# Five instruction streams in another order, in a kernel of two attention layers and two token mixers

## The chip, the core and the metric

The program runs on one core of a Trainium2 chip. Five engines work side by side, each through its own list of instructions and each strictly in that list's order: PE (matrix multiplication; its weight loads are shown apart as PEld), DVE (vector), ACT (scalar functions), POOL (general purpose) and SP, which only issues DMA transfers. They meet at semaphores. The metric is the device time of one execution in microseconds (us); less is better. Before the change the median of 3 runs is 1289.68 us (1289.52 to 1290.12).

## The reference

The input is 8 batch elements of 512 tokens by 128 features. Four blocks follow one another, each with a residual sum and a layer norm around it (`x = _layernorm(x + block(x))`):

```
A  L0_attn  rmsnorm; q, k, v, beta; EMA scan of v; delta-rule scan over 512 steps:
            S += beta * (v - S k) k^T,  o = S q;  then Wo and a gated MLP
B  L0_ffn   rmsnorm; per token a 16 x 16 softmax over heads; Wo; 8 experts mixed by a softmax gate
C  L1_attn  gated linear attention over 512 steps: state = g * state + k v^T, out = q state; Wo; layernorm
D  L1_ffn   layernorm; q, k, v; 8-head softmax attention over 512 tokens; output projection
```

Batch elements are independent; within one, A, B, C and D need each other's results in that order.

## The kernel before

**Streams.** Each block is one stream of work, and each engine has a generator `stream_a` to `stream_d` that emits its share of the block for one batch element, cut into steps by `yield`. I write A2.19 for step 19 (from 0) of stream A on batch element 2, always with the engine it belongs to. On PE an element has 37 steps of A, 17 of B, 17 of C and 78 of D. `S` is the one-time preparation of weights, in two steps.

**What sets the order.** `pipeline(engine, order, ...)` walks a string of letters, one per engine (`PE_ORDER`, `ACT_ORDER`, `DVE_ORDER`, `POOL_ORDER`); each letter emits the next step of that stream. SP has `SP_ORDER`: L loads the next batch element into `x_in` (L451), K writes the split q and k of stream D to DRAM and reads them back restacked (L465, L469), O stores an output (L456). Nothing is decided while the program runs: a step whose inputs are late holds every later step of its engine. The strings interleave up to four batch elements: while D works on element 0, C is on 1, B on 2 and A on 3.

**Chunks.** The scans of A and C run over four chunks of 128 tokens. A inverts four triangular matrices by doubling (PE A.6 to A.19, each pair answered by masked copies at L999), then goes chunk by chunk through resid, delta and state (PE A.20 to A.30), and ends in the gated MLP (A.33 to A.36). C builds its decayed attention matrix in eight levels (PE C.5 to C.12; DVE L1185 to L1189 and L999), then state and output (C.13 to C.16); two layer norms follow on DVE, POOL and ACT, and the second gives `xn`, the input of D.

**Stream B.** DVE adds the biases of q, k, v (L1078); POOL forms the products for scores (L603) and for values (L613); DVE sums them (L1085, L1101). PE B.5 to B.8 project and turn the result; PE B.8 to B.15 multiply by the experts, two at a time.

**Stream D.** PE D.0 turns `xn` and may start only when the norm statistics of the previous element's output are done (`ln_mv5`, DVE L988 of D.35), because they share the PSUM tensor `psD`. D.1 multiplies by qwT, kwT and vwT. q and k are split into three bf16 parts: ACT copies (`qk_raw`, `qk_part`), POOL subtracts (L658, then L663), and K carries the parts through DRAM. D.2 to D.33 are 32 score products, each answered by a row maximum on DVE (L1237), with three PSUM banks in turn. D.34 to D.41 bring the maxima into q's stack; D.42 to D.74 recompute the scores transposed, ACT takes the exponential (L688) and PE multiplies by v; D.75 to D.77 turn and project the output. The stretch between D.1 and D.2 I call the hole of an element: D waits there for K.

**Start.** PE waits for the first weights, then follows its string. `turn_weights` (S) waits for all other weights (`w_others`; the last is `experts`), turns five matrices (L1295, L1297) and later multiplies by `Wup`. On DVE `lay_out_weights` does the same preparation (L918 to L970).

Of the kernel before, what the change touches and what calls it, by code (L numbers as in the profile page):

```python
# [46 lines left out]
PE_ORDER = (
    "SAAAAASAAAAAAAAAAAAAAAAAAAAAAAAAAAAAAAAABABBABABAAAAAAAAAAAAAAAABABAAAAAAABAABABABABBBBBABAACCACCCCC"
    "ABCABBABABCCAACAAAAAACAACAAAAACACBABACAACABAABABAAAABABBDBBDABBAACCADDDCCDDDCDDDCDDDDADDBDABDDDADBAD"
    "DDBCDDDDDADDADDACDDDAABDADDDCDDDCADDADDDCADDADDDDDCADDDADDCADDADDCDDCDDADCADDCADDDABDABADAADABABABAD"  # L50
    "AADABBBBBBABAACDDDCADDDCCDDDCDDDDDDDDADDBDADDDBADDDACBDDBDDDDAACADDDBAADDDCDDADDDDADDACDDDDDADDACDDA"
    "DDADDCDDADCADDDDCADDDADDADDACDABCADBACADACBABAABABABABBBDBBDAACCACACCCDDDDDDDDDDABCADDDBADDDABBDCDDD"
    "BDDDDDDDDDDDADAADDDDDDDDAADDCADDDDADCADDDDADDADDCADDADDCADDADDCADDDADDDADDCDACADACADACBDABDAAAAABABB"
    "DBBDABBABBABADDDCDDCDDDDDDCDDDCDDDADCDDADDDCDDADDBDABBDDDADAACDDDADDDCDDBBDDCDDADDACDDDDADDCADDADDDA"
    "DDDDADDADDADDCADDADDCDADACDACAACADCADABBAAAAAABBDBDABABBABBABBDDDDDDDDDDDDADDADDDADDDCADDCDDCDDBDCDB"
    "DDADADCACDDDBDDBCBDADCDADDADDCADDADDDCADDADDDDCADDADDCADDADDCADDDADDDDACDADCADADACABCADBDAAAAABABBDB"
    "BDABBABBABADDDCDDCDDDDCDDCDDDBDCDDBDCDDBCDDDCDDDCDDBCDDDDCDDDBDDCDDDDDDDDCDDDDDDCDDCDDDDDCDDDCDDDDDD"
    "DDDDDDDDDBDBDBBBBBBBDDDBBDDBDDDDDDDDCDDCDDDCDDDCDDDCDDDDDDDDCDDDDCDDDDCDDDDCDDDCDDDCDDDCDDDDDCDDDCDD"
    "CDDDCDDDCDDDDDDDDDDDDDDDDDDDDDDDDDDDDDDDDDDDDDDDDDDDDDDDDDDDDDDDDDDDDDDDDDDDDDDDDDDDDDDDDDDDDD"
)  # L60
ACT_ORDER = (
    "ASAAAAAAAAAAAAAAAAAAAAAAAAAAAABABABAAAAAABAABAAABABAABABABABBAAAAAABACCCCAABABABAAAAABAAABAAABABAACB"
    "ABCBABCABAACADADDADDABACCCCAABABABAAAAAAAADDDADDDDDBDDADDBDDDADDDDDDDADDDDDADDBDDCDDBDDADCDDDDDABCAD"
    "BBBACDADBADDDADAAABACCCCAABABABAAAAAAAADDDADDDDDBDDBDDADDDDDDDADDDDADDDBDDDADBDDDDADDDDDDDACBDABCBBA"
    "DBCAAACDADDABADDCCACCAABABABAAAAAAAADDDDDDDBDADDDDBDDADDDDDADDDDADDBDDADDBDDADDDDDDDDCADDCABDBACBAAB"
    "DABCDADDADDAABCAACBCACBAAAABAAAAADDDDDDDDDDDDADDDDBDDADDBDDADDDDDDDADDDDADDBDDADDDBDCACADBACBADABABC"
    "DABDDADDAAAAAAAABABCACBCBACAAADDDDDDDDADDBDDADDBDDDADDDDDDADDDDADDBDDADDDBDDDDCADDDACBDABCBAABDABCDA"
    "DDADDAABCACBCBCBDDDDDDDDDDBDDDDDDBDDDCDDDDDDDCDDDDDDDDDDDBDDDCDBDCBDDBDDBDDBBBCCCCDDDDDDDDDDDDDDDDDD"
    "DDDDDDDDDDDCDDDDDCDDDDDDDCDCDDDDDDDDDDDDDDDDDDDDDDDDDDDDDDDDDDDDDDDDDDDDDDDDD"
)  # L70
DVE_ORDER = (
    "AASASSAAAAAAAAAAAAAAAAAAABBAABBBABABBABABABABABBBABAABAAAAAABBBBBABBBBBBAACACCCCBBAABBCBACBABBABABCA"
    "BCABABBBACBACABAACAABCABABBBABBBBDBBAACADDDDDDCDDDDDDDCDDDBDDDADADDDDDADDDDDDDCDACBABBBCABCABBBCABCA"
    "BCBACBBBABACDABACADABAABBBDABBBBBBBAADDDCADDDDDDDDDDDDDDDDDCDDDBAADDDDDDDDADCDBCBABBABABBCBACBACBACB"
    "CABBBACABDACABADACBABABBCBABBBBBBDAACACDDDDDDDCDDDCDDDBAADDDDBDDDDDDDDDDADDDDDBDBBACABACBBBABCABCABC"
    "ABBBACABACADACABDAACABBBBBBDBBABBABADDDDDDDDDDDDDDDDDDDDCCDDDDDAAADDDDDDDCDABCABCBBCBACBABBBABCABCAB"
    "CABBABACADBACADABACABBBDBBABBABBABDDDDDDDDDDDBDDDDDDDADDADDDDDACDDDDDDDCDBACBBCBABCABCABBBCABCABCABC"
    "ABABBACABDACABDAACABBBBBBDBBABBABADDDDDDDCDDDDDDDDCDDCDDDCDDDCDDBCDDDDDDDCDBCBBBCBCBBBCBCBBCDBBBBDBD"
    "BBBBBBBBDDBBDDDBDDDDDDDDDDDDDCDDDDDDDDDDDDDDCDCCCCCCCCCCDCDDDDDDDDDDDDDDDDDDDDDDDDDDDDDDDDDDDDD"
)  # L80
# [1523 lines left out]
```

## Time and profile before

| | |
|---|---|
| median of 3 runs | 1289.68 us |
| profiled execution | 1292.91 us, span of its trace 1291.2 us |
| PE / PEld busy | 949.1 / 640.9 us (74% / 50%) |
| DVE busy | 846.9 us (66%) |
| ACT / POOL busy | 531.5 / 601.5 us (41% / 47%) |
| mean granted PE clock | 0.857 of full speed |
| chain that ended last, by engine | PE 39%, DVE 26%, ACT 9%, DMA 8%, issue 7%, POOL 6%, SPq 4% |

The table gives averages over stages that differ: a start in which A works almost alone, a long middle in which all four streams overlap, and an end in which D is alone. What a change in an order is worth is read at the places where one engine waits for another.

### The profile page before, as it was taken

What the parts mean: (1) busy time and instruction counts of PE and PEld (TensorE: products, weight loads), DVE (VectorE), ACT (ScalarE), POOL (GpSimd) and SP (SyncE); (2) the same over time, 40 slices, a digit from 0 to 9 for tenths busy, and PEclk for the clock granted to TensorE, in tenths of its full rate; (3) what the DMA queues carried; (4) which work ended last, traced back from release to release, by engine and by line L of the source; (5) the groups of instructions that cost most, each with busy time, mean ns of one, the idle gap of its engine ahead of it and who ended that gap; (6) DMA issues with size and microseconds to landing.
All of it is one profiled execution on the core that took longest, in us unless ns stands there. A gap on an engine that the chain in (4) does not pass through costs nothing.

```text
span 1291.2 us, 15594 instructions
## 1 busy us (share of the span) xinstructions
PE 949.1 (74%) x5256; PEld 640.9 (50%) x5289; DVE 846.9 (66%) x1831; ACT 531.5 (41%) x1386; POOL 601.5 (47%) x669
## 2 busy tenths in 40 slices
...
GB/s 91 1 1 8 1 1 9 1 1 37 46 1 1 39 51 1 1 9 79 3 1 1 85 6 1 2 81 10 1 2 66 16 1 9 73 1 1 82 0 9
DMA packets 32320, 26.75 MB, mean 21 GB/s; under 512 B 5040, under 2 KB 30192, under 8 KB 32240
## 3 DMA queue, kind: packets, MB, share of 16 engines
...
## 4 chain that ended last, share of the span: by engine, by line
PE 39%; DVE 26%; ACT 9%; DMA 8%; issue 7%; POOL 6%; SPq 4%; DVEq 0%; another core or an unknown queue 0%; ACTq 0%; POOLq 0%
PE psA L1277 14%; PE psD L1277 12%; PE psC L1277 7%; DVE neg_max L1237 6%; DMA k_stack<-parts 5%; PE psB L1277 3%; SPq L469 3%; DVE attn_tok L1101 2%; DVE score L1085 2%; DVE decay L1189 2%; DVE space_c L1187 2%; POOL prod L603 2%; DVE space_a L999 2%; DMA parts<-qk_part 2%; ACT space_d L688 1%
## 5 line engine op out<-in xcount | busy, mean ns | idle before, releaser
L603 POOL TENSOR_TENSOR prod<-qkv 128x512 f32<-128x512 f32 x128 | 169.9, 1360 | 98.7 <-DVE qkv L1078 85.7
L1237 DVE TENSOR_REDUCE neg_max<-psD 128x1 f32<-128x512 f32 x256 | 157.4, 683 | 82.9 <-PE psD L1277 82.8
L613 POOL TENSOR_TENSOR prod<-score,qkv 128x512 f32<-128x512 f32 x128 | 162.1, 1304 | 69.7 <-ACT score L688 69.6
L1277 PE MATMUL psD<-k_stack,q_stack 96*128 96x512 bf16 x256 | 105.6, 469 | 89.7 <-DMA k_stack<-parts 75.2
L688 ACT ACTIVATE space_d<-psD 128x512 f32<-128x512 f32 x256 | 142.3, 596 | 69.3 <-PE psD L1277 59.0
L550 POOL TENSOR_TENSOR var_eps<-mv,eps_ln 128x4 f32<-128x4 f32 x32 | 6.5, 202 | 272.9 <-DVE mv L988 272.9
L1277 PE MATMUL psC<-space_c 128*128 128x128 f32 x608 | 94.1, 297 | 43.3 <-DVE g_attnT L999 37.4
L1277 PEld LDWEIGHTS psC<-space_c 128*128 128x128 f32 x608 | 83.6, 206 | 57.7 <-DVE decay L1189 43.1
L1277 PE MATMUL psA<-space_a 128*128 128x128 f32 x576 | 88.5, 309 | 27.8 <-DVE space_a L999 24.5
L1277 PEld LDWEIGHTS psD<-k_stack,q_stack 96*128 96x128 bf16 x256 | 26.3, 107 | 161.1 <-DMA k_stack<-parts 77.4
L1277 PEld LDWEIGHTS psA<-space_a 128*128 128x128 f32 x576 | 81.1, 219 | 34.6 <-DVE space_a L999 15.0
L1277 PE MATMUL psD<-q_stack,k_stack 128*128 128x512 bf16 x223 | 76.8, 387 | 20.7 <-ACT space_d L688 14.2
L1277 PE MATMUL psB<-experts,hTB 128*128 128x256 f32 x256 | 78.2, 446 | 2.8 <-DVE acc L1151 1.7
L1151 DVE SCALAR_TENSOR_TENSOR acc<-psB,mix,acc 128x128 f32<-128x128 f32 x256 | 70.2, 344 | 14.6 <-PE psB L1277 13.5
L1085 DVE TENSOR_REDUCE score<-prod 128x256 f32<-128x2048 f32 x32 | 72.7, 2273 | 2.6 <-POOL prod L603 2.6
L688 ACT ACTIVATE q_stack<-psD 32x512 bf16<-32x512 f32 x64 | 33.4, 582 | 99.4 <-PE psD L1277 99.3
L1101 DVE TENSOR_REDUCE attn_tok<-prod 128x128 f32<-128x2048 f32 x32 | 72.2, 2256 | 0.5 <-POOL prod L613 0.5
L1277 PE MATMUL psD<-space_d,v_aug 128*32 128x512 f32 x512 | 66.7, 603 | 1.2 <-issue 0.3
L688 ACT ACTIVATE join_p<-psA 128x256 f32<-128x256 f32 x48 | 18.6, 388 | 115.6 <-PE psA L1277 115.3
L1277 PEld LDWEIGHTS psD<-q_stack,k_stack 128*128 128x128 bf16 x256 | 23.2, 99 | 82.2 <-ACT space_d L688 76.2
L1277 PEld LDWEIGHTS psB<-experts,hTB 128*128 128x128 f32 x256 | 52.7, 223 | 18.9 <-DVE acc L1151 9.8
L688 ACT ACTIVATE space_a<-psA 128x512 f32<-128x512 f32 x56 | 33.4, 600 | 68.7 <-PE psA L1277 62.6
...
## 6 DMA issues: line engine op xcount, KB each, us to landing
...
```

Source lines behind the costliest of these rows:

```text
L469: sp.dma_start(to[n * HD2:(n + 1) * HD2, :, :], parts_dram[i, :, part, :].rearrange("(h d) t -> d h t", d=HD2)).then_inc(stacked.sem, 16)
L603: last = gp.tensor_tensor(prod_qk(j)[:, some], q[:, some], k[:, some], ALU.mult)
L613: last = gp.tensor_tensor(prod_pv(j)[:, some], p[:, some], v[:, some], ALU.mult)
L688: return nc.scalar.activation(out, in_, func, **more)
L999: return ve.copy_predicated(half_columns(out, l, h), mask, half_columns(source, l, h))
L1085: ve.tensor_reduce(score[:, j], prod_qk(j), AX.X, ALU.add).then_inc(dve_b.sem, dve_b.inc())
L1101: ve.tensor_reduce(attn_tok[:, j], prod_pv(j), AX.X, ALU.add).then_inc(pv_used.sem, 1)
L1151: ve.scalar_tensor_tensor(out=acc[:, j, :], in0=psB[:, n % 2, (2 * i + e) * D:(2 * i + e + 1) * D], scalar=mix[:, j, first + e:first + e + ...
L1187: ve.tensor_tensor(pairs(flat_k, m)[:, :, 0, :], pairs(flat_k, m)[:, :, 0, :], blocks[:, :, 1, :].broadcast_to([P, many, m]), ALU.mult)
L1189: ve.tensor_tensor(decay[n][:, :], blocks[:, :, 0, 0], blocks[:, :, 1, 0], ALU.mult).then_inc(decayed.sem, 1)
L1237: ve.tensor_reduce(neg_max[:, j, h:h + 1], bank(psD, n % 3), AX.X, ALU.max, negate=True).then_inc(max_done.sem, 1)
L1277: return pe.matmul(out, lhsT, rhs, start=start, stop=stop)
```

## The change

Only the five strings are replaced; every function, wait and buffer stays, and each letter occurs as often as before. The first line of PE's string and SP's string show the form of it:

```
 PE_ORDER = (
-    "SAAAAASAAAAAAAAAAAAAAAAAAAAAAAAAAAAAAAAABABBABABAAAAAAAAAAAAAAAABABAAAAAAABAABABABABBBBBABAACCACCCCC"
+    "AAAASASAAAAAAAAAAAAAAAAAAAAAAAAAAAAAAAAABABBABABAAAAAAAAAAAAAAAABAABAAAAAABAABABABABBBBBABAACCACCCCC"
...
 SP_ORDER = (
-    "LLLKOLKOLKOLKOLKOKOKOKO"
+    "LLKLOLKOKLOKLOKLOKOKOKO"
```

PE, from its first instruction on. Before:

```order
L1295 MATMUL psC<-ident,w_L_ffn_Wdown 64x128
L1297 MATMUL psD<-ident,w_L_ffn_q_w 128x128
L1297 MATMUL psD<-ident,w_L_ffn_k_w 128x128
L1297 MATMUL psD<-ident,w_L_ffn_v_w 128x128
L1297 MATMUL psD<-ident,w_L_ffn_o_w 128x128
L1282 MATMUL psA<-ident,xsA 128x128 x4
L1277 MATMUL psA<-w_L_attn_Wk,hTA 128x128 x4
L1277 MATMUL psA<-hTA,w_L_attn_Wv 128x512
L1277 MATMUL psA<-w_L_attn_beta_w,hTA 128x1 x4
L1277 MATMUL psA<-hTA,w_L_attn_Wq 128x512
L1282 MATMUL psA<-ident,kn 128x128 x4
```

PE from its first instruction on, after the change:

```order
L1282 MATMUL psA<-ident,xsA 128x128 x4
L1277 MATMUL psA<-w_L_attn_Wk,hTA 128x128 x4
L1277 MATMUL psA<-hTA,w_L_attn_Wv 128x512
L1277 MATMUL psA<-w_L_attn_beta_w,hTA 128x1 x4
L1277 MATMUL psA<-hTA,w_L_attn_Wq 128x512
L1295 MATMUL psC<-ident,w_L_ffn_Wdown 64x128
L1297 MATMUL psD<-ident,w_L_ffn_q_w 128x128
L1297 MATMUL psD<-ident,w_L_ffn_k_w 128x128
L1297 MATMUL psD<-ident,w_L_ffn_v_w 128x128
L1297 MATMUL psD<-ident,w_L_ffn_o_w 128x128
L1282 MATMUL psA<-ident,kn 128x128 x4
```

The first four steps of A on element 0 (A0.0 to A0.3) now stand ahead of S, which waits for the other weights.

PE, where stream D starts on element 0 (`psD<-ident,xn` is D0.0, the rows with `xnT` are D0.1, `experts,hTB` is B1, `space_a`, `delta`, `state`, `resid` are A2). Before:

```order
L1277 MATMUL psB<-experts,hTB 128x256 x2
L1277 MATMUL psA<-w_L_attn_Wo,space_a 128x128 x4
L1277 MATMUL psB<-experts,hTB 128x256 x4
L1282 MATMUL psD<-ident,xn 128x128 x4
L1277 MATMUL psB<-experts,hTB 128x256 x4
L1277 MATMUL psD<-xnT,qwT 128x128 x4
L1277 MATMUL psD<-xnT,kwT 128x128 x4
L1277 MATMUL psD<-vwT,xnT 128x128 x4
L1282 MATMUL psA<-ident,xsA 128x128 x4
L1277 MATMUL psB<-experts,hTB 128x256 x2
```

PE at the same place, after the change:

```order
L1277 MATMUL psA<-space_a,join_p 128x128 x4
L1277 MATMUL psA<-ident,space_a 128x128
L1282 MATMUL psD<-ident,xn 128x128 x4
L1277 MATMUL psA<-resid,space_a 128x128
L1277 MATMUL psA<-delta,kn 128x128
L1277 MATMUL psA<-ident,space_a 128x128
L1277 MATMUL psA<-state,space_a 128x128
L1277 MATMUL psD<-xnT,qwT 128x128 x4
L1277 MATMUL psD<-xnT,kwT 128x128 x4
L1277 MATMUL psD<-vwT,xnT 128x128 x4
```

D0.0 now follows A2.20 instead of A2.32 and B1.12; all of B1.7 to B1.15 and A2.24 to A2.34 stand between D0.1 and D0.2, where B1.15, A2.33 to A2.36, C1.0 and C1.1 stood. C0.7 to C0.16 now stand ahead of A2.12 on PE (before, C0.16 stood behind A2.23), and on DVE C0.12 stands ahead of A2.9 and B1.17 (before, behind A2.15 and B1.17).

POOL, where q and k of element 2 are split (L658 and L663 are D2.0 to D2.3, L630 and L631 are C3.0, L579 to L545 are A4.3). Before:

```order
L555 TENSOR_TENSOR ln_rstd<-var_eps,minus_half 128x4
L558 TENSOR_TENSOR ln_shift<-neg_mean,ln_rstd 128x4
L658 TENSOR_TENSOR space_d<-space_d,qk_part 128x512 x2
L630 TENSOR_TENSOR x4bo<-x,r_L_attn_bo 128x512
L631 TENSOR_TENSOR x4beta<-x,r_L_attn_beta 128x512
L663 TENSOR_TENSOR qk_part<-space_d,qk_part 128x512 x2
```

POOL at the same place, after the change:

```order
L622 TENSOR_TENSOR acc<-x 128x512
L543 TENSOR_TENSOR ms_eps<-ms,eps_rms 128x4
L545 TENSOR_TENSOR rstd<-ms_eps,minus_half 128x4
L658 TENSOR_TENSOR space_d<-space_d,qk_part 128x512 x2
L663 TENSOR_TENSOR qk_part<-space_d,qk_part 128x512 x2
L579 TENSOR_TENSOR xx<-x_in,x 128x512
```

The four splits of element 2 now stand together; before, C3.0 stood between them. A4.3, behind them now, stood ahead of them. For element 1 it was A3.3 that stood between D1.2 and D1.3, and now the four follow one another but for B2.11 after the first. For elements 2, 3 and 4 `xn` moves ahead too: on PE C1.16 now stands after D0.49, C2.16 after D1.54, C3.16 after D2.54 and C4.16 after D3.60 (before: after D0.71, D1.77, D2.75 and D3.76).

Two places move the other way on PE. Between D3.0 and D3.2 there now stand A5.20 to A5.35 and B4.5 to B4.15, with A5.19 just ahead of D3.0 (before: A5.33 to A5.36 and B4.10 to B4.15). And C5.12 to C5.16, which stood between D4.64 and D4.76, now stand behind D4.77, with A7.22 to A7.32 and B6.5 to B6.13 between D4.77 and D5.0; behind D5.1 and ahead of D5.2 now stand A7.33 to A7.36, C6.0 to C6.8 and B7.0 to B7.3.

## Rows read from the trace of the kernel before

**Rows 1.** The page: busy us, share of the span and instructions of each engine.

```profile
PE 949.1 (74%) x5256; PEld 640.9 (50%) x5289; DVE 846.9 (66%) x1831; ACT 531.5 (41%) x1386; POOL 601.5 (47%) x669
```

**Rows 2.** The waits: us in total, times, longest us.

```profile
PE psD L1277 <- DMA k_stack<-parts: 75.2, 8, 20.5
```

**Rows 3.** Busy time by stretch: five holes, five stretches of D, both together.

```profile
core 0: us, PE busy (x) PEld busy (x) DVE busy (x) ACT busy (x) POOL busy (x), PEclk, DMA share, GB/s
436.90:467.50 30.60, 20.96 (x96) 14.70 (x95) 15.14 (x50) 11.72 (x30) 13.39 (x15) 0.89 0.51 90
584.50:615.60 31.10, 21.01 (x87) 12.91 (x86) 9.98 (x33) 19.42 (x54) 18.70 (x24) 0.77 0.51 84
717.20:745.60 28.40, 18.22 (x81) 13.15 (x82) 14.52 (x53) 10.34 (x22) 15.01 (x19) 0.87 0.57 93
...
sum 146.00, PE 96.78 PEld 67.95 DVE 68.05 ACT 62.94 POOL 71.17; mean PE 19.36 PEld 13.59 DVE 13.61 ACT 12.59 POOL 14.23
...
467.50:584.50 117.00, 99.72 (x607) 71.02 (x612) 100.56 (x204) 55.56 (x151) 60.69 (x65) 0.91 0.01 3
...
745.60:846.80 101.20, 88.24 (x571) 61.75 (x577) 88.53 (x168) 56.71 (x154) 58.18 (x59) 0.94 0.02 5
...
sum 524.90, PE 453.93 PEld 315.31 DVE 455.85 ACT 265.31 POOL 287.87; mean PE 90.79 PEld 63.06 DVE 91.17 ACT 53.06 POOL 57.57
...
335.30:1006.20 670.90, 550.71 (x3269) 383.26 (x3294) 523.90 (x1124) 328.25 (x863) 359.04 (x383) 0.90 0.12 22
```

**Rows 4.** Timeline of the start: start us, us, engine, instruction [idle before, releaser].

```profile
17.59 1.28 ACT L688 ACTIVATE xsA<-x_in,rstd 128x128 f32<-128x128 f32 x4 [4.56 <-POOL rstd L545]
...
32.43 0.39 PE L1295 MATMUL psC<-ident,w_L_ffn_Wdown 128*64 128x128 f32 x1 [32.43 <-DMA experts<-in_L_ffn_We]
...
33.47 1.06 PE L1282 MATMUL psA<-ident,xsA 128*128 128x128 f32 x4
...
42.13 0.20 DVE L918 TENSOR_SCALAR w_L_ffn_Wg<-w_L_ffn_Wg,c_L_ffn_gamma 128x8 f32<-128x8 f32 x1
...
44.36 0.15 DVE L1017 TENSOR_TENSOR kb_scale<-rstd,neg_beta 128x4 f32<-128x4 f32 x1
...
47.56 1.12 PE L1282 MATMUL psA<-ident,kb 128*128 128x128 f32 x4
```

**Rows 5.** Timelines of POOL and PE where D starts on element 0.

```profile
275.38 4.93 POOL L613 TENSOR_TENSOR prod<-score,qkv 128x512 f32<-128x512 f32 x4 [0.98 <-ACT score L688]
...
293.31 0.20 POOL L550 TENSOR_TENSOR var_eps<-mv,eps_ln 128x4 f32<-128x4 f32 x1 [2.56 <-DVE mv L988]
...
307.77 0.60 PE L1282 MATMUL psD<-ident,xn 128*128 128x128 f32 x4
...
335.33 1.46 PE L1277 MATMUL psD<-k_stack,q_stack 96*128 96x512 bf16 x3 [7.72 <-DMA k_stack<-parts]
```

**Rows 6.** Timelines of DVE, PE and POOL around D1.0 and D2.0.

```profile
569.92 0.38 DVE L988 BATCH_NORM_AGGREGATE mv<-bn 128x2 f32<-128x6 f32 x4
...
584.53 0.65 PE L1282 MATMUL psD<-ident,xn 128*128 128x128 f32 x4
...
446.40 1.27 POOL L579 TENSOR_TENSOR xx<-x_in,x 128x512 f32<-128x512 f32 x1
...
594.36 1.26 POOL L630 TENSOR_TENSOR x4bo<-x,r_L_attn_bo 128x512 f32<-128x512 f32 x1 [1.71 <-ACT x L688]
```

**Rows 7.** Timeline of PE: A2.19 and A2.35.

```profile
282.88 1.16 PE L1277 MATMUL psA<-space_a,join_p 128*128 128x128 f32 x8
...
321.25 1.12 PE L1277 MATMUL psA<-hTA,w_L_attn_w_gate 128*128 128x512 f32 x2 [1.73 <-DVE space_a L1067]
```

**Rows 8.** Timeline of PE: C5.12, D4.77 and D5.0.

```profile
946.76 1.05 PE L1277 MATMUL psC<-space_c 128*128 128x128 f32 x8
...
964.86 1.35 PE L1277 MATMUL psD<-owT,xnT 128*128 128x128 f32 x8
...
978.82 0.66 PE L1282 MATMUL psD<-ident,xn 128*128 128x128 f32 x4 [0.67 <-ACT xn L688]
```

More of the change, by code:

```diff
@@ L47 @@
 PE_ORDER = (
-    "SAAAAASAAAAAAAAAAAAAAAAAAAAAAAAAAAAAAAAABABBABABAAAAAAAAAAAAAAAABABAAAAAAABAABABABABBBBBABAACCACCCCC"
[L49 to L57, printed above, removed]
@@ L58 @@
-    "DDDDDDDDDBDBDBBBBBBBDDDBBDDBDDDDDDDDCDDCDDDCDDDCDDDCDDDDDDDDCDDDDCDDDDCDDDDCDDDCDDDCDDDCDDDDDCDDDCDD"
+    "AAAASASAAAAAAAAAAAAAAAAAAAAAAAAAAAAAAAAABABBABABAAAAAAAAAAAAAAAABAABAAAAAABAABABABABBBBBABAACCACCCCC"
+    "ACBACBABACBBCCACAAAACACACACAAAABABAAAADAAADABAABAABABAABBABBBBAADDDCDDCDACDDCDACDDDDDDDDDDDDDDDADCAC"
+    "DADCABDDCABDCDADBABCAACADCDDABDDDADDCACDDADDADDCDDACDADDADDDDADDADDADDADDADDDADDDDDDADAADAAADDAADABB"
+    "DABABABBABBBBBBDDDADDACDDCADDCDDCDDCADCDDDCDDDACDDDCDBADCBACDDDDDDDACABBCADDDBDDDCDDACDDADDADDADDDAD"
@@ new lines @@
+    "DACDDCADDADDDADDDADDADDDDDDADDADDADAAADADABABADADABBBBABABBABBABDDDDDDDDDDDDCDACDDDCACBACADDCADDCDDD"
+    "CDDDACDDDBCDDDCACBDDDACDDDADDBBDDADDCDDCDDDDADDCDCDDADDDADDDADDDDDADDDADDDDADADADADAAAABADABAAAAAABA"
+    "BBBBABABBABBDDDDADDDCDCDDCDDDDCDDDCDDCDADCACDADCDDACDDDCDDDBCADBACABBDDDABDDDADDADDADDADDDADDDACDDDC"
+    "DDADDADDCACADDDADDDADDADDADDDDADADADAABDABAAADABABBBABABBABBABDDDDDDDDDDDCDDDDCDDDDCDDCDDCDDCDDDCADD"
+    "ACDDACABBDDDCADDADDBDBDDCDDBADDDDDDADDADDDDACADDADDDADDADDDADDDADDADDADAAADADCAABCABACACACABBABAABAB"
@@ L59 @@
+    "BBDBBBDAACACACCCCCBCBBCBDDDDDDDDDBDDDDDDDDDDDDDDDDDCDDDCDDDCCDDDDDDDDDDCDDCDDDDDDCDDDCDDDDDDDDDDDDDD"
+    "DDDDDDDDDBDBDBBBBBBBBBBDDDDCDDCDDCDDCDDCDDDDDDDDDDDDDDDDDDDDCCDDDDCDDDDCDDDDCDDDDDDCDDDCDDDDDCDDDDCD"
     "CDDDCDDDCDDDDDDDDDDDDDDDDDDDDDDDDDDDDDDDDDDDDDDDDDDDDDDDDDDDDDDDDDDDDDDDDDDDDDDDDDDDDDDDDDDDDD"
```

34 lines of the change are left out of this document (17 added, 17 removed).

## The prediction

> **What bounds the kernel now.** I read the busy shares first: PE is the busiest engine and still idle for a quarter of the span [rows 1], so no engine's total sets the time, and an order can matter. Next the list of waits: PE's longest wait in stream D is for the restacked k, 75.2 us over eight elements [rows 2]. Then the span cut at D's own marks. Stream D runs on one element after the other almost without a break: D0.0 starts at 307.77 [rows 5], D2.0 at 584.53 [rows 6], D5.0 at 978.82 [rows 8]. So the time is the start up to D0.0, then eight passages of D. A passage has two parts. In the hole (from the turn of `xn` to the first score) D waits for its splits and for K, and A, B and C may use the engines; in the three holes shown singly PE is busy 18.2 to 21.0 of 28.4 to 31.1 us, in all five 96.78 of 146.00, 66% [rows 3]. In the stretch (from the first score to the next turn) D shares PE and DVE with the others: 453.93 of 524.90 us of PE, 86%, and DVE 455.85, 87% [rows 3]. The reader is to see that work in a hole is nearly free and work in a stretch lengthens the passage.
>
> **The change part by part.** No instruction is added or removed; each part is a wait that goes or comes. I make the sum against the profiled execution, 1292.9 us (span 1291.2), which lies 3.2 us above the median of the runs shown.
>
> (a) The start. PE does nothing until the last weight lands at 32.43, because S stands first; A0's turn follows at 33.47, and DVE reaches its own preparation at 42.13 and `kb_scale` at 44.36 [rows 4]. Now A0.0 to A0.3 go ahead. Their input, the scaled x, is ready at 17.59 + 1.28 = 18.9; from the turn to the preparation the old chain took 42.13 - 33.47 = 8.7 us, so it ends at 27.5, below 32.43. The preparation then starts at 32.43 instead of 42.13, and `kb_scale` and the turn of kb (47.56) follow at the same distance. Saved: 42.13 - 32.43 = 9.7 us, all of it on the path, since A0 runs alone here. No cost beside it: what PE turns for S at 32.43 is not waited for until DVE has done the first half of its preparation. **a = -9.7**.
>
> (b) The entry of D. D0.0 needs C0's two norms. In the trace POOL ends the last product of B1 at 275.38 + 4.93 = 280.31, idles, and starts C0's first norm at 293.31, because C0's last levels queued behind B1 and A2 on DVE; D0.0 follows 14.5 us later at 307.77 and the first score 27.6 us after that, at 335.33, with PE idle for the last 7.72 [rows 5]. Now C0 runs ahead of them, and its norm can follow B1's products at once. These products move by a (9.7 earlier) and back by what C0.5 to C0.8 put ahead of B1's q, k, v: I estimate 5 us, between 0 and 13 (the whole idle time of POOL). So the norm comes at 280.3 - 9.7 + 5 = 275.6, D0.0 at 290.1 and the first score at 317.7, that is 17.7 earlier, 8.0 of it new. What PE must have done before that score, A2 up to A2.34, was done by 321.25 [rows 7], with a by 311.6: it fits into the hole. **b = -8.0**, between -13 and 0.
>
> (c) `xn` of the next elements. D2.0 started at 584.53, though the norm that frees its PSUM was done at 569.92 + 0.38 = 570.3 [rows 6]: it waited 14 us for C2, whose C2.16 stood at the end of D1 and now stands in its middle. So did D3.0 and D4.0 for less. The stretch of D1 is the long one, 117.0 us, against (524.9 - 117.0) / 4 = 102.0 in the mean of the other four [rows 3]. I take it down to that: **c = -15.0**, and nothing for the others, though C3 and C4 move ahead too, because their PE and DVE are full. The lower end: PE has 550.71 us of work between D0's first score and D5's, in 670.90 us [rows 3]; at the 86.5% of the stretches that is 636.7, so -34.2. The upper end is 0: the work that stood in the wait must go somewhere.
>
> (d) Inside the holes. A3.3 on POOL held up the split of element 1 from 446.40, C3.0 that of element 2 from 594.36 [rows 6]; these two holes are 30.6 and 31.1 us, the next 28.4 [rows 3]. Without them: -4.9. Against it, D3.2 now stands behind A5.20 to A5.35, and A5.19 just ahead of D3.0. For A2 the steps from A2.19 to A2.35 ran from 282.88 to 321.25, 38.4 us [rows 7], 10 more than the hole of 28.4. But A5.19 to A5.32 leave the stretch before it, which is shorter by some of that; I count half of the 10. **d = 0**, between -4.9 and +10.
>
> (e) D5. C5.12 started at 946.76 and D5.0 at 978.82, 32.1 us later; D4.77 was done at 964.86 + 1.35 = 966.2 [rows 8]. Now C5.12 comes behind D4.77, so D5.0 can be late to 966.2 + 32.1 = 998.3, 19.5 us later. Against that, D4's end loses these steps, and D5's hole takes C6.0 to C6.8 out of D5's stretch: from 946.76 to 964.86 D4 needed 18.1 us for its last thirteen steps amid C5, A7 and B6, and half of it is a fair guess for them with less between; the same may come back in D5. **e = +5**, between -8 and +19.5.
>
> SP's new order costs nothing that I can see: the load of x for A3 stands behind K of element 0, but A3.0 on PE only behind D0.25; those for A5 to A7 stand behind K too, and their first PE steps behind D2.14, D3.21 and D4.29, each at least twelve scores after the data of K.
>
> Sum: -9.7 - 8.0 - 15.0 + 0 + 5 = -27.7; 1292.9 - 27.7 = 1265.2 profiled, less 3.2: **1262 us**.
>
> **Rivals.**
>
> 1. Only the start counts. DVE is as full as PE in the stretches (87%), so C cannot come sooner without making A and B later, and D2's wait is only moved. Then a and b remain: 1292.9 - 17.7 = 1275.2, less 3.2, 1272; with b at 0, 1280. For it speaks that the work per passage is the same; against it the 14 us in which D2 waited for one stream.
>
> 2. Slower. PE's order now holds D behind chains of A and C that are longer than the hole: +10 before D3.2 and +19.5 before D5.0, with nothing coming back in the stretches, c and d else at 0: 1292.9 - 17.7 + 29.5 = 1304.7, less 3.2, 1301.5. It decides once these two places lose more than 17.7 beyond what the stretches give back. For it: an engine that runs strictly in order pays such a chain in full. Against: the steps that fill these places leave stretches in which PE was 86% busy.
>
> 3. More than forecast. The holes become as full as the stretches: c at -34.2, in all -46.9, 1246.0, less 3.2, 1243. For it: B1.7 to B1.15 and A2.24 to A2.34 now stand in D0's hole, and others like them in the next four. Against: those steps are chains with DVE and ACT in them. PE's granted clock, a mean over its levels of 0.5 and 1, was 0.77 in the hole of D2, with 21.01 of 31.10 us busy, and 0.91 and 0.94 in the stretches of D1 and D3 [rows 3]. The Trainium skill, page "TensorE: Matmul & The Clock Gate", section "Part 1: The HAM clock gate", says that the throttled state is the default and activity releases it (1.2 and 2.4 GHz); by that rule, with which these rows agree, fuller holes would raise the clock too, and D1's stretch at 0.94 would save some 99.72 x (1 - 0.91/0.94) = 3.2 us more. Without it the rival's time stays as worked out.
>
> That the change does not do what it says can be left aside: the strings are walked letter by letter.
>
> **How the numbers follow.** Forecast 0.45 (own range 1252 to 1270: c and e each off by some 8), rival 1 0.22, rival 2 0.17, rival 3 0.16. The range from 1235 to 1290 holds the forecast, rival 1 and nearly all of rival 3; it leaves out most of rival 2 and the fastest corner, together under 0.2. A measurement here can tell about 0.2%, 2.6 us, from no change. Faster by more than that: the forecast, nine tenths of rival 1 and rival 3, about 0.80; within it 0.05, from the edges of rivals 1 and 2; slower 0.15.
>
> **What would show it.** a: A0's turn near 19 us and `kb_scale` near 34.7. b: D0.0 near 290 and the first score near 318. c: D2.0 within a few us of the norm statistics of D1, and the stretch of D1 near 102. d: the holes of D1 and D2 near 28, that of D3 no longer than 34. e: D5.0 some 25 us behind D4.77, and D5's stretch shorter than before, as far as it comes back. The prediction is wrong if D0.0 is early and the stretches grow by as much (rival 1), or if PE idles long before D3.2 or D5.0 (rival 2).

## The result and the profile after

The changed kernel takes 1252.84 us, the median of 4 runs (1250.92 to 1255.61), against 1289.6 before (1284.37 to 1290.12): a ratio of 0.973, 95% interval 0.9697 to 0.9763, so 36.8 us less. The forecast was 1262. The span of the trace falls from 1291.2 to 1253.9 us.

The kernel before ran again beside each group of experiments, with medians from 1287.2 to 1297.2; experiments of different groups are therefore compared by their ratios to it.

The page of the kernel after, busy us, share of the span and instructions of each engine (before: [rows 1]):

```profile
PE 965.0 (77%) x5259; PEld 644.1 (51%) x5289; DVE 816.4 (65%) x1831; ACT 529.6 (42%) x1386; POOL 594.1 (47%) x669
```

DVE has the same 1831 instructions and is busy 30.5 us less. No wait that goes or comes explains that; it is taken up in the experiments. The waits after (us in total, times, longest us), against 75.2 us in eight times [rows 2]:

```profile
PE psD L1277 <- DMA k_stack<-parts: 25.4, 3, 20.3
```

K is still carried for every element; in five of the eight PE now has work of A, B or C until it has landed. Busy time by stretch after, columns as in [rows 3], cut at D's marks to within 0.4 us: the holes of D1, D2 and D3, the stretches of D1 and D2, and the time from D0's first score to D5's.

```profile
core 0: us, PE busy (x) PEld busy (x) DVE busy (x) ACT busy (x) POOL busy (x), PEclk, DMA share, GB/s
420.90:451.30 30.40, 26.06 (x122) 19.02 (x122) 16.26 (x52) 16.45 (x53) 15.73 (x20) 0.84 0.53 96
549.70:578.30 28.60, 27.91 (x124) 22.53 (x124) 14.40 (x45) 13.68 (x42) 11.71 (x12) 0.76 0.59 102
666.20:707.90 41.70, 36.13 (x145) 28.12 (x146) 20.56 (x52) 15.58 (x46) 15.21 (x18) 0.71 0.41 70
...
451.30:549.70 98.40, 83.14 (x535) 56.89 (x539) 84.29 (x176) 48.66 (x122) 56.01 (x59) 0.95 0.00 1
578.30:666.20 87.90, 76.56 (x497) 49.80 (x500) 78.73 (x170) 50.35 (x127) 55.92 (x60) 0.96 0.00 1
...
318.10:981.60 663.50, 572.17 (x3360) 394.82 (x3381) 514.32 (x1152) 336.96 (x892) 363.54 (x395) 0.92 0.13 22
```

The holes are fuller (the one of D2: 27.91 of 28.60 us of PE, before 21.01 of 31.10), the stretches shorter (D1: 98.4 instead of 117.0), and the five passages take 663.5 instead of 670.9 us.

All comparisons below use one table. A passage runs from one element's first score to the next one's; "last" runs from D7's first score to the end of the last step. Each figure is a difference of two start times on PE's timeline (us, one profiled execution each; the first score itself lies between 314 and 326 in the kernels that share the new head).

| kernel | first score of D0 | D0 | D1 | D2 | D3 | D4 | D5 | D6 | last |
|---|---|---|---|---|---|---|---|---|---|
| before | 335.3 | 132.2 | 148.2 | 129.9 | 129.8 | 130.9 | 115.2 | 106.7 | 60.3 |
| after | 318.5 | 132.9 | 127.0 | 129.7 | 127.9 | 145.9 | 103.0 | 104.0 | 62.2 |
| e1_start | 325.5 | 132.9 | 147.5 | 129.3 | 129.8 | 129.3 | 112.4 | 105.7 | 63.5 |
| e2_head | 323.0 | 130.0 | 148.0 | 127.1 | 127.8 | 129.4 | 116.2 | 105.4 | 63.4 |
| e3_rest | 334.8 | 129.0 | 126.1 | 130.3 | 128.2 | 148.3 | 100.4 | 104.4 | 62.3 |
| e4_tail | 316.6 | 132.9 | 127.0 | 129.7 | 127.0 | 137.0 | 115.5 | 105.5 | 62.1 |
| n1_port_before | 326.9 | 130.1 | 137.4 | 123.7 | 121.2 | 124.2 | 109.4 | 104.7 | 61.5 |
| n2_port_after | 314.4 | 132.4 | 125.8 | 130.0 | 129.1 | 145.8 | 102.7 | 103.3 | 62.3 |
| e5_sp | 332.3 | 132.9 | 130.4 | 134.3 | 131.7 | 145.0 | 103.5 | 102.7 | 62.1 |
| e7_pool | 316.9 | 129.4 | 127.8 | 133.2 | 128.0 | 148.4 | 101.0 | 103.3 | 62.3 |
| m_before | 337.7 | 130.4 | 141.5 | 124.7 | 126.8 | 123.8 | 110.0 | 106.5 | 61.8 |
| m_after | 326.2 | 132.1 | 124.8 | 128.5 | 127.6 | 145.7 | 103.5 | 103.5 | 62.5 |
| m_mix | 322.4 | 132.3 | 147.0 | 125.4 | 124.6 | 126.2 | 110.3 | 105.5 | 61.8 |
| m_mix2 | 320.3 | 129.4 | 124.6 | 129.3 | 130.8 | 125.9 | 110.9 | 103.4 | 62.5 |

From before to after: -16.8 at the first score, then +0.7, -21.2, -0.2, -1.9, +15.0, -12.2, -2.7 and +1.9, in all -37.3. So the gain lies in two places, the start with the entry of D, and D1; D4 loses, and D5 wins most of that back.

### The profile page after: what moved, and what is told of

Its sections match the earlier page's. It is cut to its first block, busy times and chain, and to the rows that moved or that the text cites. A ratio compares the mean times of both kernels' runs of the same rounds, so it can differ in the third digit from the quotient of the medians.

```text
span 1253.9 us, 15597 instructions
## 1 busy us (share of the span) xinstructions
PE 965.0 (77%) x5259; PEld 644.1 (51%) x5289; DVE 816.4 (65%) x1831; ACT 529.6 (42%) x1386; POOL 594.1 (47%) x669
## 3 DMA queue, kind: packets, MB, share of 16 engines
q1 hardware_dynamic: 32240, 25.75, 11.6%
## 4 chain that ended last, share of the span: by engine, by line
PE 50%; DVE 24%; ACT 11%; issue 6%; POOL 5%; SPq 2%; DMA 2%; DVEq 0%; another core or an unknown queue 0%; ACTq 0%; POOLq 0%
PE psA L1277 20%; PE psD L1277 14%; PE psC L1277 8%; DVE neg_max L1237 6%; PE psB L1277 6%; ACT space_d L688 2%; DVE attn_tok L1101 2%; DVE score L1085 2%; DVE space_a L999 1%; ACT space_c L688 1%; DVE bn L983 1%; SPq L477 1%; DVE acc L1151 1%; ACT x L688 1%; DVE space_c L1187 1%
## 5 line engine op out<-in xcount | busy, mean ns | idle before, releaser
L603 POOL TENSOR_TENSOR prod<-qkv 128x512 f32<-128x512 f32 x128 | 165.0, 1323 | 96.8 <-DVE qkv L1078 90.8
L613 POOL TENSOR_TENSOR prod<-score,qkv 128x512 f32<-128x512 f32 x128 | 161.2, 1293 | 59.0 <-ACT score L688 58.9
L1237 DVE TENSOR_REDUCE neg_max<-psD 128x1 f32<-128x512 f32 x256 | 158.3, 680 | 34.1 <-PE psD L1277 33.9
L1277 PE MATMUL psD<-k_stack,q_stack 96*128 96x512 bf16 x256 | 107.9, 472 | 46.2 <-DMA k_stack<-parts 25.4
L1277 PE MATMUL psC<-space_c 128*128 128x128 f32 x608 | 97.7, 304 | 35.7 <-DVE g_attnT L999 27.5
L1277 PE MATMUL psA<-space_a 128*128 128x128 f32 x576 | 85.0, 299 | 23.7 <-DVE space_a L999 20.6
L1277 PE MATMUL psD<-q_stack,k_stack 128*128 128x512 bf16 x226 | 79.6, 396 | 22.5 <-ACT space_d L688 15.8
L1277 PEld LDWEIGHTS psA<-space_a 128*128 128x128 f32 x576 | 77.5, 209 | 34.4 <-issue 17.6
L1277 PE MATMUL psB<-experts,hTB 128*128 128x256 f32 x256 | 71.7, 417 | 8.1 <-DVE acc L1151 7.1
L1277 PEld LDWEIGHTS psB<-experts,hTB 128*128 128x128 f32 x256 | 48.9, 206 | 25.1 <-DVE acc L1151 15.9
## 6 DMA issues: line engine op xcount, KB each, us to landing
q_stack<-parts SPq DMA_DIRECT2D x48, 128.0 KB, 4.4
k_stack<-parts SPq DMA_DIRECT2D x48, 128.0 KB, 7.3
```

The costliest lines, as they stand in the source:

```text
L603: last = gp.tensor_tensor(prod_qk(j)[:, some], q[:, some], k[:, some], ALU.mult)
L613: last = gp.tensor_tensor(prod_pv(j)[:, some], p[:, some], v[:, some], ALU.mult)
L1237: ve.tensor_reduce(neg_max[:, j, h:h + 1], bank(psD, n % 3), AX.X, ALU.max, negate=True).then_inc(max_done.sem, 1)
L1277: return pe.matmul(out, lhsT, rhs, start=start, stop=stop)
```

## The experiments

**One: which part of the order gains.** Four kernels take one part of the new order each. In e1 only the first letters of PE move:

```
 PE_ORDER = (
-    "SAAAAASAAAA...
+    "AAAASASAAAA...
```

e2, e3 and e4 join the two orders: so many letters of the first on each engine, and then the letters that are left, in the second one's order.

```
            first order  PE  ACT  DVE  POOL  SP  then
 e2_head    new          164 121  136  50    4   old     (up to D0's first score)
 e3_rest    old          168 125  140  53    4   new     (up to D0's first score)
 e4_tail    new          761 510  534  157   16  old     (up to D4's first score)
```

> Before's orders, with one letter moved in PE's string: S behind the first four steps of A (the second S stays). Theory of the prediction (the start is all on the path): 9.7 us less than before, about 1280. Rival (A on element 0 has slack before D starts, or what comes 9.7 us earlier waits for something else later): no change, 1289 to 1290.

> The changed orders up to the first score of D on element 0 (318 us in the changed trace), then the steps that are left in the order of before. Theory (parts a and b add to the rest): 17.2 us less than before, about 1272. Rival (what the head gains is given back in the stretches, whose PE and DVE are full): 1280 or more.

> The orders of before up to the first score of D on element 0 (335 us), then the steps that are left in the changed order. Theory (parts add): the 37 us less the head's 17.2, about 20 less than before, 1270. Rival (the rest gains only because the head has drawn C1's and A2's work apart): 1280 to 1290.

> The changed orders up to the first score of D on element 4 (836 us), then the steps that are left in the order of before, in which C5 is done before D4 ends. Theory (D4's passage is 14.7 us longer in the changed trace, D5's 12.0 and D6's 2.6 shorter, the end 1.9 longer: the parts belong together): about the time of the changed kernel less 2, 1251. First rival (the late C5 is a loss of its own, 14.7 us): 1238. Second rival (D5's gain is a gain of its own and the long D4 has another cause): 1265.

Measured: e1 1279.79 (ratio 0.9927, 0.9898 to 0.9955), e2 1276.86 (0.9914, 0.9883 to 0.9946), e3 1267.24 (0.9827, 0.9795 to 0.9859), e4 1257.77 (0.9747, 0.9707 to 0.9788). The two parts add up: 1289.1 - 1276.9 = 12.2 for the head, 1289.1 - 1267.2 = 21.9 for the rest, 34.1 together against 36.8 for the whole. e2 lies between its theory (1272) and its rival (1280): its first score had come 12.4 us earlier, not 17.2. In e2 the passages go back to the old ones (D1 148.0), in e3 they are the new ones (D1 126.1). e4 rules out its first rival (1238) and lies between its theory (1251) and its second rival (1265): in this pair of orders the late C5 is no loss on balance, as the old order from D4 on gives D4 back 8.9 us and takes 12.5 in D5.

**Two: why DVE is busy less.** The costliest DVE groups that changed are C's level multiplications, two for q and k and one for the decay. The groups of the kernel before (out<-in, shapes, count | busy us, mean ns of one | idle before, releaser):

```profile
L1187 DVE TENSOR_TENSOR space_c<-space_c,decay 128x256 f32<-128x256 f32 x56 | 45.7, 817 | 0.0
L1189 DVE TENSOR_TENSOR decay<-decay 128x256 f32<-128x256 f32 (+6 forms) x56 | 40.4, 721 | 0.0
L1185 DVE TENSOR_TENSOR space_c<-space_c,decay 128x256 f32<-128x256 f32 x56 | 38.0, 678 | 19.3 <-PE psC L1277 19.3
```

The same groups of the kernel after:

```profile
L1187 DVE TENSOR_TENSOR space_c<-space_c,decay 128x256 f32<-128x256 f32 x56 | 31.9, 570 | 0.0
...
L1185 DVE TENSOR_TENSOR space_c<-space_c,decay 128x256 f32<-128x256 f32 x56 | 28.2, 503 | 26.9 <-PE psC L1277 26.5
...
L1189 DVE TENSOR_TENSOR decay<-decay 128x256 f32<-128x256 f32 (+6 forms) x56 | 22.3, 397 | 0.0
```

That is 124.1 us before and 82.4 after, 41.7 less; DVE's other groups together take 11.2 more (all of DVE is busy 30.5 less). The timelines of DVE and POOL of the kernel before, where C2's first and last levels run (start us, us), show what makes one of them long:

```profile
503.44 1.26 POOL L603 TENSOR_TENSOR prod<-qkv 128x512 f32<-128x512 f32 x1
...
504.67 1.44 POOL L603 TENSOR_TENSOR prod<-qkv 128x512 f32<-128x512 f32 x1
...
504.91 1.48 DVE L1187 TENSOR_TENSOR space_c<-space_c,decay 128x256 f32<-128x256 f32 x1
506.31 1.48 DVE L1189 TENSOR_TENSOR decay<-decay 128x256 f32<-128x256 f32 x1
...
557.73 0.42 DVE L1187 TENSOR_TENSOR space_c<-space_c,decay 128x256 f32<-128x256 f32 x1
```

The POOL product that starts at 504.67 ends at 506.11, and the DVE instruction that started beside it ends at 504.91 + 1.48 = 506.39, 0.28 later; the next again takes 1.48. With POOL silent the same instruction takes 0.42. The Trainium skill, page "SBUF — State Buffer", section "Who interferes with whom", says that a DVE instruction with two SBUF inputs contends with a GpSimd instruction that reads SBUF. Its section "SBUF: two separate sides" says that whichever of the two starts first has the shared pair of ports for the whole instruction. The trace agrees with both (0.42 us alone, 1.48 beside a product, and the end just behind the product's end).

To test it, n1 and n2 take one of the two inputs from PSUM, in the old and in the new order, with a minimum in place of the product. The instructions, their sizes and their waits stay, but C's products with the decay are left out, so the result is not the reference's:

```
-ve.tensor_tensor(pairs(flat_q, m)[:, :, 1, :], pairs(flat_q, m)[:, :, 1, :],
-                 blocks[:, :, 0, :].broadcast_to([P, many, m]), ALU.mult)
+ve.tensor_tensor(pairs(flat_q, m)[:, :, 1, :], pairs(bank(psC, 0), m)[:, :, 1, :],
+                 pairs(flat_q, m)[:, :, 1, :], ALU.min)
...
```

> The order before, but the three DVE multiplications of C's levels (L1185, L1187, L1189) take one of their two inputs from the PSUM tensor psC instead of SBUF, as a minimum instead of a product; so C's decay products are replaced and the kernel computes something else, with the same instructions, sizes and waits. In the order before these three lines take 124.1 us of DVE in all, in the order after 82.4 us: 1.1 to 1.4 us apiece where POOL forms products at the same time, 0.33 to 0.42 us where it does not. Theory (DVE and POOL get in each other's way on SBUF, and part of the gain of the new order is that C2 and C4 left POOL's products): with one input in PSUM the three lines take about the same in both orders, 60 to 85 us, and this kernel is faster than the one before by a third to a half of the 41.7 us that go, so 1268 to 1277 us. Rival (the longer times only fill waits of DVE, the order alone makes the gain): within 4 us of 1289.6.

> The order after with the same replacement (L1185, L1187, L1189 with one input from PSUM, minimum for product; C's decay products are replaced). Theory (part of the gain is the contention that went): little of it is left to take away here, so 1243 to 1253 us, and the gap to the kernel with the order before and the same replacement shrinks from 37 to 17 to 28 us. Rival (the order alone): 1249 to 1255 us and a gap of 33 to 41 us.

Measured: n1 1248.11 (0.9642, 0.9583 to 0.9702), n2 1249.83 (0.9642, 0.9595 to 0.9689), in one group. The same three lines in n1:

```profile
L1185 DVE TENSOR_TENSOR space_c<-psC,space_c 128x256 f32<-128x256 f32 x56 | 23.4, 419 | 19.7 <-PE psC L1277 19.6
L1187 DVE TENSOR_TENSOR space_c<-psC,space_c 128x256 f32<-128x256 f32 x56 | 23.1, 412 | 0.0
...
L1189 DVE TENSOR_TENSOR decay<-psC,decay 128x256 f32<-128x256 f32 (+6 forms) x56 | 12.4, 221 | 0.0
```

They take 58.9 us in n1, 0.42 us apiece for q and k although POOL forms its products beside them, and 59.0 in n2. n1 comes some 20 us below the range I had expected (1268 to 1277), and the gap between the two orders does not shrink to 17 to 28 us; it is gone. From D0's first score to the end the table gives 953.1 us before and 912.4 in n1, so the old order loses 40.7 us to the collisions in these two executions (38 by the ratio of the medians, 46.2 us, less the 8.4 by which n1's first score comes earlier). For the new order it is 932.6 after and 931.4 in n2. So with the collisions the new order of the middle is 20 us better, and without them it is 19 us worse, or 14 by the medians (n2's is 1.7 above n1's, and its first score came 12.6 earlier), since n1's profiled execution was 4 us faster than its median. What the new order gains there it gains by keeping C's levels out of POOL's way; D2, D3 and D4 pass in 123.7, 121.2 and 124.2 us in n1 and in 130.0, 129.1 and 145.8 in n2. By itself the new order is clearly better only in D1, 125.8 against 137.4, and in D5, 102.7 against 109.4, which gives back part of what D4 loses.

**Three: two queues of the new order.** e5 puts the old string back on SP alone, e7 moves two pairs of splits on POOL.

```
 SP_ORDER = (
-    "LLKLOLKOKLOKLOKLOKOKOKO"
+    "LLLKOLKOLKOLKOLKOKOKOKO"
...
 POOL_ORDER: D3.3, D3.4 ahead of B4.10; D5.3, D5.4 ahead of C6.0
```

> The new order on PE, ACT, DVE and POOL with the old string on SP: the four loads of x stand ahead of K again. Theory of the prediction (SP's new order costs and gains nothing): 1249 to 1256 us, as the kernel after, with k_stack's median landing at 7.3 to 7.8 us. Rival (a load of x ahead of K delays K, or K ahead of it delays A): 3 us or more off, with a longer wait of PE for k_stack (25.4 us in all after) or of POOL for x_in.

> The new order with one edit on POOL: the second splits of elements 3 and 5 (D3.3 and D3.4, D5.3 and D5.4) stand ahead of B4.10 and C6.0 instead of behind them. In the kernel after, POOL's B4.10 and B4.11 stand between the two splits of element 3, and its hole is 41.7 us; C6.0 stands there for element 5, and its hole is 35.0. Theory 1 (a hole ends with the last split plus K): holes of about 37 and 30 us, and the time 5 to 10 us lower, 1243 to 1248. Theory 2 (a stretch grows by what the hole did not do; PE works through the hole of D3 without a wait of 3 us): both holes shorter, the stretches behind them longer by as much, 1250 to 1256 us.

e5: 1280.19 (0.9874, 0.9826 to 0.9921). My theory falls: with the old SP order the span is 1277.8 us, 23.9 more than after, and e7 of the same group is at 1256.57. SP's transfers in e5 where K of element 0 is due:

```profile
313.50 0.37 SPq L451 DMA_DIRECT2D x_in<-in_L_attn_x  x1
313.91 0.98 SPq L465 DMA_DIRECT2D parts<-qk_part  x2
```

And in the kernel after:

```profile
298.77 1.45 SPq L465 DMA_DIRECT2D parts<-qk_part  x2
...
312.59 0.40 SPq L451 DMA_DIRECT2D x_in<-in_L_attn_x  x1
```

The load of x for A3 waits until A2 has read the last x, and K stands behind it on SP. POOL's and PE's timelines in e5 show both ends of that:

```profile
298.46 2.27 POOL L663 TENSOR_TENSOR qk_part<-space_d,qk_part 128x512 bf16<-128x512 f32 x2 [2.87 <-ACT qk_part L688]
...
312.21 1.27 POOL L579 TENSOR_TENSOR xx<-x_in,x 128x512 f32<-128x512 f32 x1 [9.14 <-DVE x L1058]
...
332.34 1.46 PE L1277 MATMUL psD<-k_stack,q_stack 96*128 96x512 bf16 x3 [12.77 <-DMA k_stack<-parts]
```

The splits are done at 300.7, the load may start at 312.21 + 1.27 = 313.5, and K goes at 313.91: 13 us late, and PE idles 12.77. The holes of D0 and D3 are 45.5 and 49.3 us there, 32.6 and 41.9 after. In the kernel before, with the same SP string, the load went at 308.45 and K at 317.93, when its own splits were done: D came later there, and the load had gone by then.

e7: 1256.57 (0.9699, 0.9648 to 0.975), not to be told from the kernel after. POOL's second split of element 3 and PE's first score, in the kernel after:

```profile
687.38 1.15 POOL L663 TENSOR_TENSOR qk_part<-space_d,qk_part 128x512 bf16<-128x512 f32 x1
...
707.26 1.03 PE L1277 MATMUL psB<-experts,hTB 128*128 128x256 f32 x4
708.12 0.81 PE L1277 MATMUL psD<-k_stack,q_stack 96*128 96x512 bf16 x3
```

And in e7:

```profile
682.11 1.15 POOL L663 TENSOR_TENSOR qk_part<-space_d,qk_part 128x512 bf16<-128x512 f32 x1 [4.38 <-ACT qk_part L688]
...
706.42 1.03 PE L1277 MATMUL psB<-experts,hTB 128*128 128x256 f32 x4
707.28 0.81 PE L1277 MATMUL psD<-k_stack,q_stack 96*128 96x512 bf16 x3
```

The split is 5.3 us earlier and the first score 0.8; in both, the score follows B4.15's matmuls without a wait. The hole of D3 (41.9 after, 45.9 in e7) ends when PE has worked through A5.35 and B4.15, not when K has come; theory 1 falls. So does the part of theory 2 that had the holes shorter.

**Four: fewer collisions, and a better join.** The merged kernels do q's and k's multiplication in one DVE instruction (with g_q and g_kT in neighbouring slots), so that it meets one product of POOL instead of two:

```
-ve.tensor_tensor(pairs(flat_q, m)[:, :, 1, :], ...)
-ve.tensor_tensor(pairs(flat_k, m)[:, :, 0, :], ...)
+half = flat_q[:, :]
+both = bass.AP(half.tensor, half.offset + m, [half.ap[0], [T - m, 2], [2 * m, many], [1, m]])
+d0 = decay[n - 1][:, :]
+by = bass.AP(d0.tensor, d0.offset, [d0.ap[0], [1, 2], [2, many], [0, m]])
+ve.tensor_tensor(both, both, by, ALU.mult)
```

m_mix and m_mix2 have the merge and joined orders: new up to D2's first score (463 letters of PE), and new up to D3's first score (615 letters), then the old one.

> The order before; at each C level the two multiplications of q and k (L1185, L1187) become one DVE instruction over both (q and k in neighbouring slots), so 56 DVE instructions fewer and the same products. In the order before one of these instructions takes 0.42 us alone and 1.48 us where POOL forms products, and there it ends 0.28 us after a POOL instruction did, each time. Theory (DVE and POOL take turns, one instruction each): the merged one takes 0.7 to 0.8 us alone and 1.7 to 1.9 where POOL is at work, a third of the collisions goes, some 21 us of DVE; by the replacement of all three (65 us of DVE gave 41 us of time) that is 13 us: 1270 to 1282. Rival (both share a bandwidth, and the time goes by elements): no gain beyond the fixed time of 56 instructions, 1286 to 1292.

> The order after with the same merge of L1185 and L1187. Few collisions are left here, and taking all of them away moved the time by 3 us at most. Theory: 1247 to 1252. Rival (DVE is not what holds C here at all): 1251 to 1256.

> The order after up to D2's first score, the order before from there on, and the same merge of L1185 and L1187. Without the collisions D2, D3 and D4 passed in 124, 121 and 124 us in the old order and in 130, 129 and 146 in the new one, and D0 and D1 in 130 and 137 against 133 and 126; so this takes each order where it is the better one. Without the merge the sum of measured passages is 578.3 + 672.8 = 1251 us of span, as the kernel after; the merge takes a third of some 32 us of collisions from C3 to C6. Theory (the new order gains in the middle only by keeping C out of POOL's way): 1241 to 1248, faster than the kernel after. Rival (the new order of the middle is the better one by itself): 1253 to 1262.

> As the kernel before this one, but the two orders are joined at D3's first score, where every engine has done the same steps in both to within two; the join at D2's first score had left C3.0 to C3.5 of PE ahead of that score, and D2's hole was 48.8 us. From the measured passages: 707.9 us to D3's first score with the new order, then 124.6 + 126.2 + 110.3 + 105.5 + 61.8 = 528.4 with the old order and the merge: a span of 1236. Theory (the old order of the middle is the better one once fewer of C's multiplications meet POOL's products): 1234 to 1244, faster than the kernel after by 10 or more. Rival (the gain of those passages only makes up for what the join had left undone): 1250 to 1256.

Measured: m_before 1269.21 (0.9823, 0.9776 to 0.9869), m_after 1255.44 (0.9707, 0.9665 to 0.9748), m_mix 1253.75 (0.9713, 0.967 to 0.9756), m_mix2 1243.59 (1241.19 to 1245.69; 0.9655, 0.9615 to 0.9695). The merge alone brings the old order some 23 us by its ratio, more than the 13 I had worked out: its multiplications fall from 124.1 to 91.8 us (53.6 and 38.2), 32 less and not 21. To the new order it brings nothing that can be told, as the rival said. In m_before, one of POOL's products and the merged DVE instruction that starts 0.05 us behind it, and the same instruction with POOL silent:

```profile
537.69 1.27 POOL L613 TENSOR_TENSOR prod<-score,qkv 128x512 f32<-128x512 f32 x1 [1.55 <-ACT score L688]
...
537.74 1.76 DVE L1189 TENSOR_TENSOR space_c<-space_c,decay 128x512 f32<-128x512 f32 x1
...
550.95 0.68 DVE L1189 TENSOR_TENSOR space_c<-space_c,decay 128x512 f32<-128x512 f32 x1
```

The merged instruction with twice the elements takes 1.76 us beside a product and 0.68 alone, so it waits 1.08 us, as one of the two did (1.48 - 0.42 = 1.06): the wait goes by instructions, not by elements.

m_mix missed its 1241 to 1248 and fell into the rival's 1253 to 1262. The join cost it that: C3.0 to C3.5 came before D2.2, the hole of D2 was 48.8 us (31.6 in m_before), and D1's passage 147.0 (124.8 in m_after). Its later passages are those of m_before to within 2.4 us. m_mix2, joined where both orders have done the same, comes in at the upper edge of what I expected (D3's passage is 130.8 instead of 124.6), and is the fastest kernel that computes the reference's result. Its runs lie 5 us and more below all runs of the kernel after, and its interval ends (0.9695) where that one's begins (0.9697). D4 takes 125.9 us in it and 145.7 in m_after; D5 7.4 more.

## Why the prediction was right, and where it was not

**a, the start: right.** PE's first turn, the preparation on DVE and `kb_scale` after (before: [rows 4]):

```profile
19.03 1.09 PE L1282 MATMUL psA<-ident,xsA 128*128 128x128 f32 x4 [19.03 <-ACT xsA L688]
...
32.44 0.23 DVE L918 TENSOR_SCALAR w_L_ffn_Wg<-w_L_ffn_Wg,c_L_ffn_gamma 128x8 f32<-128x8 f32 x1 [4.52 <-DMA experts<-in_L_ffn_We]
...
34.70 0.14 DVE L1017 TENSOR_TENSOR kb_scale<-rstd,neg_beta 128x4 f32<-128x4 f32 x1
```

Forecast: 19, 32.43 and 34.7. e1 alone measures 9.3 us by its medians, for -9.7.

**b, the entry: right in size, with two errors that cancel.** After (before: [rows 5]):

```profile
262.55 10.00 POOL L613 TENSOR_TENSOR prod<-score,qkv 128x512 f32<-128x512 f32 x8 [0.94 <-ACT score L688]
...
272.51 0.19 POOL L550 TENSOR_TENSOR var_eps<-mv,eps_ln 128x4 f32<-128x4 f32 x1
...
285.88 0.60 PE L1282 MATMUL psD<-ident,xn 128*128 128x128 f32 x4
...
317.63 1.02 PE L1277 MATMUL psA<-hTA,w_L_attn_w_up 128*128 128x512 f32 x2
318.49 0.81 PE L1277 MATMUL psD<-k_stack,q_stack 96*128 96x512 bf16 x3
```

C0's first norm follows B1's products at once, at 272.51 (forecast 275.6), and D0.0 comes 13.4 us later, at 285.88 (forecast 290.1). But the hole is 32.6 us, not 27.6: PE works on A2 until the score, without a wait for K. So "it fits into the hole" was wrong by 5.0 us, and the first score fell at 318.5 for the forecast 317.7. Of this profile's 16.8 us the joined e2 shows 12.2 in its time.

**c, D2 no longer waits: the step happened, and it was mis-sized and only half understood.** After (before: [rows 6]):

```profile
546.55 0.38 DVE L988 BATCH_NORM_AGGREGATE mv<-bn 128x2 f32<-128x6 f32 x4
...
549.88 1.06 PE L1282 MATMUL psD<-ident,xn 128*128 128x128 f32 x4
```

D2.0 starts 3 us behind the norm statistics instead of 14. The stretch of D1 went to 98.4 us (forecast 102), and its passage lost 21.2 for the 15.0 of c. I had put the long stretch down to C2's place in the order. In the trace C2's multiplications alone take 21.8 us before and 10.2 after, 11.6 us inside that passage. With the collisions away the old order passes D1 in 137.4 us: of the 21.2 about half was the order, about half the collisions.

**d, the holes: right as a sum over three passages, wrong in its parts.** D1's hole stayed at 30.3 us, D2's is 28.5 as expected, D3's is 41.9 where I had said no longer than 34. A5.20 to A5.35 and B4.5 to B4.15 cost the hole of D3 13.6 us, not 10; the stretch before it, D2's, lost 13.8 (101.6 to 87.8). That is all and not half, but not by the order alone: with one input in PSUM the same hole grows by 14.1 us from n1 to n2 (27.9 to 42.0) and the stretch loses 7.8 (95.8 to 88.0), about half as I had counted. The rest was the collisions. The gain in D1's hole that I counted for the moved A3.3 did not come.

**e, D5: late as forecast, cheaper in the sum, but not by the order.** After (before: [rows 8]):

```profile
918.83 2.37 PE L1277 MATMUL psD<-owT,xnT 128*128 128x128 f32 x8 [0.46 <-ACT xnT L688]
921.13 2.08 PE L1277 MATMUL psC<-space_c 128*128 128x128 f32 x8
...
946.86 0.60 PE L1282 MATMUL psD<-ident,xn 128*128 128x128 f32 x4
```

D5.0 starts 25.7 us behind the end of D4.77 (forecast 25). D4's passage grows by 15.0, D5, D6 and the last part win back 13.0: +2.0 for the +5, which I had set between +10 and +1 (19.5 less half of 18.1 us, once or twice). Without the collisions the same part is dearer: from D4's first score to the end n1 takes 399.9 us and n2 414.1, +14.2.

**SP: the new order costs nothing, as I said, but it was not idle.** I compared each load of x with the step that needs it, and never asked what K would wait for under the old string once D runs earlier. e5 says 24 us: without SP's new string most of the gain would not be there.

**Rivals 1 and 3, and the clock.** Rival 1, by which only the start counts, falls: e3, without the new start, gains 21.9 us. As rival 3 had it, the holes did become as full as the stretches, but the time did not fall to 1243. Nor did the granted clock rise in them: in the holes of D1, D2 and D3 it was 0.84, 0.76 and 0.71, against 0.89, 0.77 and 0.87 before [rows 3]; in the stretch of D1 it went from 0.91 to 0.95. The rule of the Trainium skill that I had cited there (page "TensorE: Matmul & The Clock Gate", section "Part 1: The HAM clock gate") I had turned into a forecast for the holes; by these rows that forecast fails. The rows of the kernel before already spoke against it: the holes of D1 and D2, with PE busy 20.96 of 30.60 us and 21.01 of 31.10, were at 0.89 and 0.77 [rows 3].

**What was missing.** The sum began with "No instruction is added or removed; each part is a wait that goes or comes". That is the step that failed. The durations were taken as fixed, and 41.7 us of DVE's went away because the orders changed what ran beside what. By the runs with one input in PSUM, the new order of the middle (c, d and e, which I had at -10 together) costs 19 us by itself, or 14 by the medians: D1 gains 11.6 us there, D2 loses 6.3, D3 7.9, D0 2.3, and D4 to the end 14.2. With the collisions it gains 20, because it loses almost nothing to them where the old order loses some 40. So it was in part luck that the time came out 9 us below the forecast (and 10 above rival 3's 1243): two errors of opposite sign, the cost of the order too low and the collisions left out. Rival 2's price (long chains ahead of D3.2 and D5.0) was paid, by n2 against n1: 6.3 us in D2's passage, which ends at D3.2, and 21.6 in D4's, which ends at D5.2 and of which D5 gives back 6.7. The 7.9 of D3's passage lies at neither place. The collisions that went covered all of it. Which of the moved steps makes each of those three passages longer was not tried apart. With the merge in, the old order is the better one from D3's first score to the end: 529.0 us in m_before and 533.5 in m_mix2, against 542.8 in m_after (9 and 4 us by the medians, for 14 and 9).
